# Self projection: rotary half exchange in feature order (dimension, head), RMS scale from the variance, another order of the steps

### What is the reference?

```python
x = x + xattn(_layernorm(x), ctx, ctx, ...)          # cross attention, 1601 context rows
h0 = _layernorm(x)                                   # eps 1e-5
r  = h0 * rsqrt(mean(h0 * h0) + 1e-6) * g1           # RMS norm
q  = (r @ wq) per head ; k = (r @ wk) per head ; v = (r @ wv)
_rotate_half(x): x1, x2 = split(x, 2); return concatenate([-x2, x1])
q  = q * cos + _rotate_half(q) * sin                 # the same for k
h  = h0 + attention(q, k, v, causal) @ wo
y  = h + moe(rmsnorm(h, g2))                         # 8 experts, top 2
x  = x + y
```

### Which lines change?

In `prepare_weights` the columns of Wq, Wk, wq and wk, and the biases, go into the order (dimension, head) in place of (head, dimension). The first 128 features are then the first halves of all heads and the last 128 the second halves, so that the exchanged half is the other of the two 128-row chunks of the same product. The copies `wq_rot` and `wk_rot` and their products go away, and two PSUM tiles are used in turn for q and k. The tables of cosines and sines and the loads of both attention stages follow the new order. The mean square for the RMS scale is computed as variance / (variance + eps) from the first statistics; `h0` and `x_rms` are both made from `x1` by ScalarE. The parts of each turn have other lags and another order, and the stores of x1 and h0 are separate.

```diff
-                for src, dst in (("wq", "wq_rot"), ("wk", "wk_rot")):
-                    s = keep[src][:, :, :].rearrange("p c (h t d) -> p (c h) t d", t=2, d=HD // 2)
-                    d = keep[dst][:, :, :].rearrange("p c (h t d) -> p (c h) t d", t=2, d=HD // 2)
-                    nc.scalar.mul(d[:, :, 0, :], s[:, :, 1, :], -1.0)
-                    last = nc.scalar.copy(d[:, :, 1, :], s[:, :, 0, :])
-                last.then_inc(rot_ready, 1)
-                act.wait_ge(rot_ready, 1)
+                for n in ("wq", "wk"):
+                    last = nc.scalar.copy(keep[n][:, :, :].rearrange("p c (d h) -> p c d h", d=HD),
+                                          raw[n][:, :, :].rearrange("p c (h d) -> p c d h", d=HD))
+                last.then_inc(by_dim_kept, 1)
...
                 def load_kq(v):
                     for r in range(PAIRS):
                         sp.dma_start(kp[v.buf][r * HD:(r + 1) * HD, :, :],
-                                     k_parts[v.batch, K_PARTS[r], v.rows, :].rearrange("(j d) n -> d j n", d=HD))\
-                          .then_inc(kq_in[v.buf], 16)
+                                     k_parts[v.batch, K_PARTS[r], :, :].rearrange("(d h) n -> d h n", d=HD)[:, v.heads, :],
+                                     max_dma_last_dim=kv * 2).then_inc(kq_in[v.buf], 16)
                         sp.dma_start(qp[v.buf][r * HD:(r + 1) * HD, :, :],
-                                     q_parts[v.batch, Q_PARTS[r], v.rows, :].rearrange("(j d) n -> d j n", d=HD))\
-                          .then_inc(kq_in[v.buf], 16)
+                                     q_parts[v.batch, Q_PARTS[r], :, :].rearrange("(d h) n -> d h n", d=HD)[:, v.heads, :],
+                                     max_dma_last_dim=SEQ * 2).then_inc(kq_in[v.buf], 16)
...
-                turns(sp, batches, ((0, load), (4, store_k), (3, store_v), (2, store_rows), (3, store_q)))
+                sp.sem_inc(x1_sent, 16)
+                sp.sem_inc(h0_sent, 16)
+                turns(sp, batches, ((5, store_k), (4, store_v), (3, store_h0), (4, store_q), (2, store_x1), (0, load)))
...
                 def rope_products(w, b):
                     pe.wait_ge(rope_read, b * 2 + w + 1)
-                    for ps, weights in ((ps_a, ("wq", "wk")[w]), (ps_b, ("wq_rot", "wk_rot")[w])):
-                        for o in range(KC):
-                            for i in range(KC):
-                                last = nc.tensor.matmul(ps[:, o, :], keep[weights][:, i, o * P:(o + 1) * P],
-                                                        xT[:, i, :], start=(i == 0), stop=(i == KC - 1))
+                    for o in range(KC):
+                        for i in range(KC):
+                            last = nc.tensor.matmul(ps_qk[w][:, o, :], keep[("wq", "wk")[w]][:, i, o * P:(o + 1) * P],
+                                                    xT[:, i, :], start=(i == 0), stop=(i == KC - 1))
...
-                turns(pe, batches, ((1, turn_rows), (0, out_product), (1, q_products), (1, v_product),
-                                    (1, k_products)))
+                turns(pe, batches, ((3, turn_rows), (2, out_product), (3, q_products), (3, v_product),
+                                    (3, k_products)))
...
-                    dve.wait_ge(rows_sent, (b + 1) * 32)
+                    dve.wait_ge(x1_sent, (b + 1) * 16)
+                    dve.wait_ge(xr_ready, b + 1)
+                    dve.wait_ge(h0_ready, b + 1)
                     nc.vector.tensor_tensor(x1[:, :, :], ps_o[:, :, :], xb[:, :, :], ALU.add).then_inc(x1_ready, 1)
                     dve.drain()
                     norm.moments(nc, dve, x1).then_inc(mv_ready, 1)
 
-                def layer_norm(b):
+                def minus(out, factor):
+                    return nc.vector.scalar_tensor_tensor(out=out[:, :], in0=norm.mv[:, :, 0], scalar=-1.0,
+                                                          in1=factor[:, :], op0=ALU.mult, op1=ALU.mult)
+
+                def mean_square(b):
                     dve.wait_ge(std_ready, b + 1)
                     nc.vector.reciprocal(norm.rstd[:, :], norm.std[:, :])
                     dve.drain()
-                    dve.wait_ge(xr_ready, b + 1)
-                    for t in range(QT):
-                        last = nc.vector.tensor_scalar(h0[:, t, :], x1[:, t, :], norm.mv[:, t, 0:1],
-                                                       norm.rstd[:, t:t + 1], ALU.subtract, ALU.mult)
-                    last.then_inc(h0_ready, 1)
+                    nc.vector.tensor_tensor(norm.square[:, :], norm.rstd[:, :], norm.rstd[:, :], ALU.mult)
+                    minus(minus_mean[0], norm.rstd)
                     dve.drain()
-                    norm.mean_square(nc, dve, h0).then_inc(ms_ready, 1)
-
-                def rms_inverse(b):
+                    nc.vector.tensor_tensor(norm.ms[:, :], norm.square[:, :], norm.mv[:, :, 1], ALU.mult)\
+                      .then_inc(ms_ready, 1)
+
+                def both_scales(b):
                     dve.wait_ge(rms_ready, b + 1)
-                    nc.vector.reciprocal(norm.rrms[:, :], norm.rms[:, :]).then_inc(rrms_ready, 1)
+                    nc.vector.reciprocal(norm.rrms[:, :], norm.rms[:, :])
+                    dve.drain()
+                    nc.vector.tensor_tensor(scale[:, :], norm.rstd[:, :], norm.rrms[:, :], ALU.mult)
+                    dve.drain()
+                    minus(minus_mean[1], scale).then_inc(scale_ready, 1)
 
                 def rope(w, b):
                     dve.wait_ge(rope_done, b * 2 + w + 1)
                     dve.wait_ge(full_ready[w], b + 1)
                     for i in range(KC):
-                        nc.vector.tensor_tensor(t1[w][:, i, :], ps_a[:, i, :], keep["cos_" + "qk"[w]][:, :], ALU.mult)
-                        last = nc.vector.tensor_tensor(t2[w][:, i, :], ps_b[:, i, :], keep["sin_" + "qk"[w]][:, :],
-                                                       ALU.mult)
+                        nc.vector.tensor_tensor(t1[w][:, i, :], ps_qk[w][:, i, :], keep["cos_" + "qk"[w]][:, :],
+                                                ALU.mult)
+                    nc.vector.scalar_tensor_tensor(out=t2[w][:, 0, :], in0=ps_qk[w][:, 1, :], scalar=-1.0,
+                                                   in1=keep["sin_" + "qk"[w]][:, :], op0=ALU.mult, op1=ALU.mult)
+                    last = nc.vector.tensor_tensor(t2[w][:, 1, :], ps_qk[w][:, 0, :], keep["sin_" + "qk"[w]][:, :],
+                                                   ALU.mult)
                     last.then_inc(rope_read, 1)
...
-                turns(dve, batches, ((3, lambda b: subtract_high(1, b)), (1, residual), (0, divide),
-                                     (2, lambda b: rope(0, b)), (1, layer_norm), (1, rms_inverse),
-                                     (2, lambda b: subtract_high(0, b)), (2, lambda b: rope(1, b))))
+                turns(dve, batches, ((4, lambda b: rope(1, b)), (4, lambda b: subtract_high(0, b)), (2, residual),
+                                     (1, divide), (2, mean_square), (2, both_scales),
+                                     (4, lambda b: subtract_high(1, b)), (3, lambda b: rope(0, b))))
...
                 def scale_rows(b):
-                    act.wait_ge(rrms_ready, b + 1)
+                    act.wait_ge(scale_ready, b + 1)
                     for t in range(QT):
-                        last = nc.scalar.activation(xr[:, t, :], h0[:, t, :], ACT.Copy, scale=norm.rrms[:, t:t + 1])
+                        last = nc.scalar.activation(xr[:, t, :], x1[:, t, :], ACT.Identity, scale=scale[:, t:t + 1],
+                                                    bias=minus_mean[1][:, t:t + 1])
                     last.then_inc(xr_ready, 1)
+
+                def layer_norm(b):
+                    act.wait_ge(h0_sent, (b + 1) * 16)
+                    for t in range(QT):
+                        last = nc.scalar.activation(h0[:, t, :], x1[:, t, :], ACT.Identity, scale=norm.rstd[:, t:t + 1],
+                                                    bias=minus_mean[0][:, t:t + 1])
+                    last.then_inc(h0_ready, 1)
...
-                turns(act, batches, ((1, take_turned), (2, lambda b: high(1, b)), (0, deviation),
-                                     (2, lambda b: middle(1, b)), (1, take_v), (1, lambda b: high(0, b)),
-                                     (0, root_mean_square), (0, scale_rows), (1, lambda b: middle(0, b))))
+                turns(act, batches, ((4, lambda b: high(0, b)), (3, take_turned), (4, lambda b: middle(0, b)),
+                                     (4, lambda b: high(1, b)), (2, deviation), (2, root_mean_square),
+                                     (2, scale_rows), (4, lambda b: middle(1, b)), (3, take_v), (2, layer_norm)))
...
-                def add_and_split(w, b):
-                    pool.wait_ge(rope_read, b * 2 + w + 2)
+                def add_rotated(w, b):
```

(85 more changed lines are left out.)

### What does the profiler show before the change?

The page is one execution under the profiler, slowest core; times in us unless marked ns, Lnnn a source line. Parts: engine busy times, 40 slices in busy tenths (PEclk is TensorE's granted clock), DMA queues, the critical chain, the costliest instruction groups (busy, mean ns, idle before and its releaser), DMA issues. The chain is left out here.

```text
span 3054.3 us, 58451 instructions
## 1 busy us (share of the span) xinstructions
PE 2689.5 (88%) x14782; PEld 1372.2 (45%) x14783; DVE 1808.9 (59%) x3881; ACT 1442.7 (47%) x2927; POOL 588.5 (19%) x815
## 2 busy tenths in 40 slices
PE   7996999999999999999968968888845399999996
PEld 4664233333333333333315534444434377777775
DVE  4664988787878787878815746555523522222221
ACT  2332377676767676767762325555611022222221
POOL 2444100000000000000003541111113433333332
PEclk9998799999999999999988988999966799999998
DMA  6776655555545454545315646766655211211223
GB/s 203 228 216 168 74 62 62 62 62 62 62 60 65 51 66 52 66 51 66 41 33 171 191 132 124 132 128 126 119 155 182 87 31 31 34 31 31 33 33 74
DMA packets 496920, 279.26 MB, mean 91 GB/s; under 512 B 309520, under 2 KB 463008, under 8 KB 496512
## 3 DMA queue, kind: packets, MB, share of 16 engines
q1 hardware_dynamic: 466176, 235.90, 40.5%
q0 software_dynamic: 16192, 30.16, 5.1%
q10 hardware_dynamic: 14336, 10.63, 1.1%
HBM read 176.41 MB, written 103.57 MB: 92 GB/s over the span
## 5 line engine op out<-in xcount | busy, mean ns | idle before, releaser
L731 DVE TENSOR_REDUCE att_cross_neg_max<-att_cross_ps_s 128x1 f32<-128x401 f32 x2048 | 1031.0, 567 | 222.3 <-PE att_cross_ps_s L650 219.9
L806 ACT ACTIVATE att_cross_probs<-att_cross_ps_st 128x512 f32<-128x512 f32 (+1 forms) x1664 | 882.9, 601 | 342.7 <-PE att_cross_ps_st L669 324.7
L650 PE MATMUL att_cross_ps_s<-att_cross_k_pack,att_cross_q_pack 96*128 96x401 bf16 x2048 | 665.9, 348 | 29.1 <-DMA att_cross_q_pack<-q_parts 28.6
L669 PE MATMUL att_cross_ps_st<-att_cross_q_pack,att_cross_k_pack 99*128 99x512 bf16 (+1 forms) x1664 | 641.9, 389 | 34.9 <-issue 28.8
L684 PE MATMUL att_cross_ps_o<-att_cross_probs,att_cross_v_tiles 128*32 128x512 f32 (+1 forms) x3328 | 451.7, 615 | 0.1
L650 PEld LDWEIGHTS att_cross_ps_s<-att_cross_k_pack,att_cross_q_pack 96*128 96x128 bf16 x2048 | 203.3, 99 | 402.0 <-DVE att_cross_neg_max L731 236.2
L731 DVE TENSOR_REDUCE att_self_neg_max<-att_self_ps_s 128x1 f32<-128x128 f32 (+3 forms) x512 | 225.1, 486 | 170.6 <-PE att_self_ps_s L653 167.2
L669 PEld LDWEIGHTS att_cross_ps_st<-att_cross_q_pack,att_cross_k_pack 99*128 99x128 bf16 (+1 forms) x1664 | 165.6, 100 | 339.1 <-ACT att_cross_probs L806 192.4
L806 ACT ACTIVATE att_self_probs<-att_self_ps_st 128x256 f32<-128x256 f32 (+3 forms) x512 | 207.1, 441 | 156.9 <-PE att_self_ps_st L672 146.6
L1803 DVE COPY moe_hiddenT<-moe_ps_h 128x256 f32<-128x256 f32 x142 | 60.3, 425 | 296.7 <-PE moe_ps_h L1706 296.7
L777 POOL CAST att_cross_neg_max_parts<-att_cross_neg_max_merged 128x16 bf16<-128x16 f32 x32 | 6.3, 196 | 1190.5 <-DVE att_cross_neg_max_merged L724 1190.5
(11 more groups left out here) (222 smaller groups left out, 3059.0 us busy)
## 6 DMA issues: line engine op xcount, KB each, us to landing
att_cross_k_pack<-k_parts SPq DMA_DIRECT2D x192, 200.1 KB, 6.6
k_parts<-in_part SPq DMA_DIRECT2D x72, 256.0 KB, 3.1
in_rows<-in_ctx_dram SPq DMA_DIRECT2D x24, 512.0 KB, 4.3
v_rows<-in_v_biased SPq DMA_DIRECT2D x24, 512.0 KB, 2.9
att_cross_q_pack<-q_parts SPq DMA_DIRECT2D x192, 64.0 KB, 7.6
att_cross_v_tiles<-v_rows SPq DMA_DIRECT2D x128, 96.0 KB
att_self_k_pack<-k_parts SPq DMA_DIRECT2D x192, 64.0 KB, 3.5
att_self_q_pack<-q_parts SPq DMA_DIRECT2D x192, 64.0 KB, 3.6
```

The source lines that it names most:

```text
L650: mm = nc.tensor.matmul(ps_s[bank][:, 0:w], qp[v.buf][0:SROWS, j, q * P:(q + 1) * P], kp[v.buf][0:SROWS, j, s:s + w], start=True, stop=not ...
L669: mm = nc.tensor.matmul(ps_st[bank_of_step[s]][0:rows, q0:SEQ], kp[u.buf][0:MROWS, j, t * P:t * P + rows], qp[u.buf][0:MROWS, j, q0:SEQ], ...
L731: nc.vector.tensor_reduce(nmax[v.odd][:, j * QT + q, i:i + 1], ps_s[bank][:, 0:w], AX.X, ALU.max, negate=True).then_inc(s_read, 1)
L806: nc.scalar.activation(pr[0:rows, (u.odd * STEPS + s) % RING, q0:SEQ], ps_st[bank_of_step[s]][0:rows, q0:SEQ], ACT.Exp).then_inc(exp_done, 1)
```

### How fast was the old version?

| | |
|---|---|
| median of 3 runs | 3050.87 us (3049.5 to 3056.14) |
| profiled execution, its own time | 3056.09 us |
| its span in the profile | 3054.3 us |
| mean granted TensorE clock | 0.931 |
| busy over the span: PE, DVE, ACT, POOL | 2689.5, 1808.9, 1442.7, 588.5 us |
| last store of the cross attention, first load of `project_self`, issued at | 1583.24 us, 1596.38 us |
| first product with wq | starts 1629.80 us |
| last rotation multiply for a key ends | 1807.33 us |
| last store of `project_self` issued | 1815.38 us |
| first product of the self attention | starts 1830.12 us |

### What was expected?

TensorE, busy 21.75 of 23.0 us a batch in the self projection, was taken as the bound. Seven shorter periods (47 us) plus some 4 us gave about 51, 50 us net after small costs: 3001 us, range 2988 to 3022.

### What happened to the run time?

Faster: a run takes 1.5% less time than it did.

The changed kernel takes 3003.45 us (median of 4, 3003.11 to 3009.28) against 3050.84 us, a ratio of 0.9846 with a 95% interval of 0.9829 to 0.9863. The profiled execution took 3009.28 us, its span is 3007.6 us, so the two profiled spans differ by 46.7 us.

| stretch | before | after | difference |
|---|---|---|---|
| start to the first load of `project_self` | 1596.4 | 1596.6 | +0.2 |
| first load to first q product | 33.4 | 30.6 | -2.8 |
| first q product to the end of the last k product | 175.0 | 134.7 | -40.3 |
| from there to the first self-attention product | 25.3 | 27.4 | +2.1 |
| self attention, to the first product of `finish_self` | 413.6 | 407.3 | -6.3 |

A forecast was written before the change was run, and what follows sets the result against it.

The forecast's parts named there:

- TensorE bounds this stage: Self projection: TensorE, busy 21.75 us of a 23.0 us batch at full clock, was said to set the period.
- 7.2 us a batch, all on the engine that sets the period: Self projection: removing the products with rotated weights takes 7.2 us a batch off TensorE, leaving about 14.6 us.
- VectorE is left with about 11.5 us: Self projection: VectorE loses layer norm (3.3 us a batch) and second statistics (1.4), leaving about 11.5 us from 16.46.
- A period of 16.3 us: Self projection: TensorE and transfers at about 14.6 us, plus single buffers and hand-overs, give 16.3 us a batch, from 23.0.
- 51 us between the first and the last product: Self projection, first q to last k product: 47 us from seven periods plus some 4 us of last-batch rotated products saved.
- the 47 forecast: Self projection: seven periods, each shortened from 23.0 to 16.3 us, were to save 47 us.
- the 50 us net: Whole kernel: about 51 us saved, less a little at the start and about 1 us for weight copies.
- a small cost: Start of the self projection: the longer lag was to cost a little; no separate size given.
- The attention stages … zero: Both attention stages: they load the same bytes in another order, taken as zero change.
- strided copies of weights about 1 us: Weight preparation: copying weights with strides into the new feature order was to cost about 1 us.
- The danger named: Both attention stages: reads by head slow loads 1 us in each of 64 units, costing 64 us, 3065 us; slower chance 0.06.

### Why the time came out inside the range, and what was wrong behind it

**The main cause.** The gain is in the self projection, where a batch takes 18.1 us in place of 23.0. The rotated products had to go for that (with each q and k product made twice in the changed kernel the period is 21.5 us, all of it TensorE's, and the whole kernel takes 0.9978 of the time before), but they were not what held the old kernel. With the single products and the old norms and turns the period stays at 22.96 us and the time at 0.9997 of the time before. What held it was one closed chain of 22.98 us over VectorE, ScalarE and GpSimd without a TensorE instruction: k's subtraction, the residual addition and its statistics on VectorE; a square root and a cast on ScalarE; the lowest part of k, the bias additions and the rotation's addition for q on GpSimd; a cast, a root, the scaling of the rows and a cast on ScalarE; the lowest part of q and the rotation's addition for k on GpSimd; k's cast on ScalarE, and k's subtraction again. It was partly made of queue order alone: the second root needs nothing from GpSimd, but stands in ScalarE's queue behind a cast that does. The new order of parts opens it: with single products, the new order alone gives 20.93 us, the new norms alone 23.61, both 18.12. So the removal of the products gives nothing without the order, the order and norms give 1.5 us a batch without the removal, and together they give 4.9 us a batch and 41.1 us in the stage.

**"TensorE bounds this stage": wrong.** The prediction took 21.75 us busy out of 23.0 at full clock for the bound. The sign was in the same trace: TensorE waited 1.25 us in every period for the scaled rows, and in a stage bound by TensorE its wait is nothing, as with the q and k products made twice in the changed kernel (21.50 of 21.50 us busy). With single products, old norms and old turns the removed work turned into a wait of 6.26 us at that same place. The Trainium skill, "Perfetto Trace Analysis", section "Optimization Strategy", has the step that was left out: look for the gaps on the engine that is most contended, and for what ends them. The trace agrees, since the one gap led to the chain.

**"7.2 us a batch, all on the engine that sets the period": right in size, wrong in place.** The products were 7.2 us and went away, but the period fell by 4.9.

**"VectorE is left with about 11.5 us": too low.** It is busy for 14.3 us of 18.0. With the new norms and the old turns it has 12.9 us in a period of 23.6. The new order adds the rest, 1.0 us of it by one subtraction that takes 2.20 us in place of 1.23.

**"A period of 16.3 us" from transfers at 14.5 us a batch and hand-overs: the step failed in size, and partly in its reason.** It is 18.1. The 1.7 us put on top of TensorE's and the transfers' 14.6 for hand-overs had no measured row behind them. The transfers grew only to 15.4 us a batch (85.0% of 18.1) and do not set the period: with 1.0 MB of 4.6 MB a batch left out, their share fell from 85% to 63% and the period stayed at 18.11. The hand-overs do. The new chain is, in the changed kernel, ScalarE's cast for k's middle part, GpSimd's subtraction for k's lowest part and its rotation addition for q (the first of the two in the third line), then ScalarE's cast and VectorE's subtraction for q:

```profile
1687.52 1.03 ACT L1163 CAST slf_roped_part<-slf_roped_rest 128x1024 bf16<-128x1024 f32 x1
...
1688.63 2.14 POOL L1189 TENSOR_TENSOR slf_roped_part<-slf_roped_rest,slf_roped_part 128x1024 bf16<-128x1024 f32 x1 [3.15 <-ACT slf_roped_part L1163]
...
1690.73 4.66 POOL L1184 TENSOR_TENSOR slf_roped<-slf_rope_cos,slf_rope_sin 128x1024 f32<-128x1024 f32 x2
```

```profile
1693.20 1.04 ACT L1159 CAST slf_roped_part<-slf_roped 128x1024 bf16<-128x1024 f32 x1 [1.76 <-POOL slf_roped L1184]
...
1694.27 2.20 DVE L1107 TENSOR_TENSOR slf_roped_rest<-slf_roped,slf_roped_part 128x1024 f32<-128x1024 f32 x1 [2.85 <-ACT slf_roped_part L1159]
...
1696.40 1.21 DVE L1066 TENSOR_TENSOR slf_x<-slf_ps_o,slf_x_biased 128x1024 f32<-128x1024 f32 x1
```

After it come the statistics, the scales, ScalarE's scaling, and then, by queue order alone, k's middle cast, which releases GpSimd's lowest part again. From 1687.52 to 1705.76 are 18.24 us, the length of that period:

```profile
1703.78 2.08 ACT L1133 ACTIVATE slf_x_rms<-slf_x,slf_norm_minus_mean,slf_norm_scale 128x256 f32<-128x256 f32 x4 [1.31 <-DVE slf_norm_minus_mean L1071]
...
1705.76 1.03 ACT L1163 CAST slf_roped_part<-slf_roped_rest 128x1024 bf16<-128x1024 f32 x1
```

Exchanging only these two GpSimd parts, so that q's addition comes before k's lowest part, brought the mean period to 17.31 us and the stage to 186.0 us from 192.6.

**"51 us between the first and the last product": 40.3 us.** The seven periods gave 36.4 us of the 47 forecast, for the reason above, and the last batch's own products 3.9 of the 4. The stage as a whole gave 41.1 us, which alone would make 3009.7 us, still inside the range. That the measured 47.4 us came so near the 50 us net is luck. Of the difference, 2.8 us were saved ahead of the first product, where the prediction expected a small cost: that stretch takes 30.3 to 30.6 us in the four kernels with the new norms and all loads, and 33.3 to 33.7 us in the three with the old norms. And the profiled self attention was 6.3 us shorter. That cannot be put down to the change: in six more kernels with the same instructions for the attention as the changed one, it took 401.7 to 414.0 us, and the kernel before has 413.6. Whether reading the heads in the new order gives or costs something within those 12 us stays open.

**"The attention stages … zero" and "strided copies of weights about 1 us": nothing in the traces speaks against them, but neither is measured alone.** The stretch with the weights and the cross attention, up to the first load of the stage, is 0.2 us longer (1596.6 us; 1595.3 to 1599.3 in the six other kernels). In the profiles everything outside the stage took 2821 us before the change and 2807 to 2822 us in the seven kernels with the new reads. The danger named, a microsecond more in each of 64 units, did not appear.

### What carries over to other kernels?

Before work is taken off the busiest engine, look at what ends its idle time in one period and follow that backwards through the in-order queues until the same instruction comes again: if the loop's length equals the period and leaves the engine out, removing the engine's work gives nothing. In a software pipeline the order of parts within a turn is part of that loop, and two parts without any data between them can be its links. A speed-up that needs three edits is best tested by undoing each alone.

### What did the runs show of the hardware?

VectorE's subtraction of 128x1024 float32 takes 1.23 us alone, and 2.20 us where GpSimd's addition with two SBUF inputs was already running (1694.27, against the second of GpSimd's two additions above, which ended at 1695.39); with the old order and the old norms the two did not meet, and all 16 subtractions took 1.21 to 1.23 us. It looks like a wait of 1.1 us until the addition ended and then the usual 1.1. The Trainium skill, "SBUF — State Buffer", section "SBUF: two separate sides", describes the port pair that GpSimd and VectorE share as an exclusive lock held for the whole instruction, against VectorE instructions with two SBUF inputs; the trace agrees with it, and so does the kernel with q's addition ahead of k's lowest part: VectorE's subtraction at 1674.24 took 1.98 us and ended 1.1 us after GpSimd's subtraction, and the addition that GpSimd started at 1675.10, while VectorE's ran, took 3.34 us in place of 2.37. The meeting puts about 1 us into the new chain of 18 us.

TensorE's granted clock was 1.00 (2.4 GHz) in the kernel before, with one idle stretch of 1.25 us per period. With single products, old norms and old turns, where TensorE waited 6.26 us in each period, it was 0.85 over the period and 0.50 (1.2 GHz) just behind the wait, from 1692.13 to 1695.00. The 16 products with Wo took 5.09 us there in place of 3.62. That cost nothing, since TensorE was not in the chain. With q's addition ahead of k's lowest part it did cost: behind a wait of 2.44 us the same products took 5.31 us at a mean granted clock of 0.67, and the residual addition waited 1.30 us for them; behind waits of 1.39 and 1.09 us the clock stayed at 1.00.
